# Differential attention: the turned difference goes into the bank of the pair's second exponentials, and the scores rotate over four banks

### What does this kernel compute?

```python
def _L1_attn_ref(x, w_q12, w_k12, w_v, lambda_q1, ...):
    q1, q2 = jnp.split(x @ w_q12, 2, axis=-1)
    k1, k2 = jnp.split(x @ w_k12, 2, axis=-1)
    v = x @ w_v
    attn1 = jnp.einsum('bqd,bkd->bqk', q1, k1) * scale
    attn2 = jnp.einsum('bqd,bkd->bqk', q2, k2) * scale
    diff = softmax(attn1) - lam_full * softmax(attn2)
    out = jnp.einsum('bqk,bkd->bqd', diff, v)
    rms = jnp.sqrt(jnp.mean(out * out, axis=-1, keepdims=True) + EPS)
    return out / rms * (1.0 - LAMBDA_INIT)
x = x + _L1_attn_ref(xn, ...) + _L1_ffn_ref(xn, ...)
```

### What was edited?

The scores rotate over four banks (1 to 4). The turned difference of a pair is written over the pair's second exponentials, in their bank, and copied out from there. A score item that reuses the bank of an odd one now waits for that copy, and one that reuses the bank of an even one waits for its exponential, four items back. Bank 1 alone for the turn, and the wait of a turn for the copy before it, are gone. The turn's planned time moves from 2t + 4.3 to 2t + 3.5 steps on all engines that have it as an item (TensorE and ScalarE).

```diff
         for t in range(NT):
             yield t0 + (2 * t + 2.6) * step, ("c", b, t)
-            yield t0 + (2 * t + 4.3) * step, ("T", b, t)
+            yield t0 + (2 * t + 3.5) * step, ("T", b, t)
             yield t0 + (2 * t + 5.5) * step, ("w", b, t)
...
+        def score_bank(b, u):
+            return bank[1 + (D_PLAN.nth("s", "s", b, u) - 1) % 4][:]
...
 # VectorE: row maximum and difference
-                v.tensor_reduce(dmx[:, u:u + 1], bank[2 + (n - 1) % 3][:], X, ALU.max, negate=True).then_inc(D_mx, 1)
+                v.tensor_reduce(dmx[:, u:u + 1], score_bank(b, u), X, ALU.max, negate=True).then_inc(D_mx, 1)
...
-                second = bank[2 + (D_PLAN.nth("s", "s", b, u + 1) - 1) % 3][:]
-                v.scalar_tensor_tensor(out=pr_[:, t, :], in0=second, scalar=dco[:, t % 2:t % 2 + 1],
+                v.scalar_tensor_tensor(out=pr_[:, t, :], in0=score_bank(b, u + 1), scalar=dco[:, t % 2:t % 2 + 1],
...
 # ScalarE: exponential and copy of the turned difference
-                scores = bank[2 + (n - 1) % 3][:]
+                scores = score_bank(b, u)
...
-                a.copy(dfT[:, t % 2, :], bank[1][:]).then_inc(D_te, 1)
+                a.copy(dfT[:, t % 2, :], score_bank(b, 2 * t + 1)).then_inc(D_te, 1)
...
 # TensorE: scores and turn
-                old = D_PLAN.back("s", ("s", b, u), 3)
+                old = D_PLAN.back("s", ("s", b, u), 4)
                 if old and old[2] % 2:
-                    pe.wait_ge(D_df, D_PLAN.nth("c", "c", old[1], old[2] // 2))
+                    pe.wait_ge(D_te, D_PLAN.nth("T", "T", old[1], old[2] // 2))
                 elif old:
-                    pe.wait_ge(D_ex, n - 3)
+                    pe.wait_ge(D_ex, n - 4)
...
-                t_.matmul(bank[2 + (n - 1) % 3][:], qk[:, b % 2, h, t * P:(t + 1) * P], qk[:, b % 2, 2 + h, :], start=True,
+                t_.matmul(score_bank(b, u), qk[:, b % 2, h, t * P:(t + 1) * P], qk[:, b % 2, 2 + h, :], start=True,
                           stop=True).then_inc(D_sf, 1)
...
                 pe.wait_ge(D_df, n)
-                if n > 1:
-                    pe.wait_ge(D_te, n - 1)
                 for m in range(NT):
-                    ins = t_.transpose(bank[1][:, m * P:(m + 1) * P], pr_[:, t, m * P:(m + 1) * P], ident[:])
+                    ins = t_.transpose(score_bank(b, 2 * t + 1)[:, m * P:(m + 1) * P], pr_[:, t, m * P:(m + 1) * P], ident[:])
```

### What did one profiled run look like?

One profiled execution on the slowest core, in us unless ns is written; L12 is line 12 of the kernel. 1 busy time (PEld: TensorE's weight loads), 2 busy tenths in 40 slices (PEclk: granted clock), 3 DMA queues, 4 the chain that ended last, 5 costly groups with the idle time before them and its releaser, 6 DMA issues.

```text
span 1112.4 us, 20698 instructions
## 1 busy us (share of the span) xinstructions
PE 921.2 (83%) x6587; PEld 618.4 (56%) x6624; DVE 727.3 (65%) x1512; ACT 623.2 (56%) x1123; POOL 568.5 (51%) x643
## 2 busy tenths in 40 slices
PE   7488879988999899899999757566789885999990
PEld 4266654476555455455555344344556554998880
DVE  6688861026777677677677368999847683546456
ACT  6466654513887687687777546234468663343420
POOL 3300019270666575566632218699404772778772
PEclk9899999999999999999999969679879897999995
DMA  5011111343101010010100099000011112133229
GB/s 140 1 76 76 75 77 57 133 144 112 30 21 31 21 30 20 21 30 20 30 20 20 1 153 267 28 1 1 0 39 33 51 31 81 60 95 90 72 68 270
DMA packets 75567, 70.23 MB, mean 63 GB/s; under 512 B 6706, under 2 KB 68604, under 8 KB 73440
## 3 DMA queue, kind: packets, MB, share of 16 engines
q1 hardware_dynamic: 65120, 59.84, 19.5%
q0 software_dynamic: 4608, 6.64, 2.0%
q10 hardware_dynamic: 5760, 2.70, 0.9%
HBM read 32.04 MB, written 31.60 MB: 57 GB/s over the span
## 4 chain that ended last, share of the span: by engine, by line
PE 31%; DVE 18%; POOL 10%; issue 9%; DMA 2%; ACT 2%; SPq 1%; DVEq 0%; ACTq 0%; POOLq 0%
PE banks L1977 6%; PE banks L1949 5%; PE banks L1963 5%; POOL y_dram L974 4%; PE banks L2003 3%; DVE B_mneg L1149 2%; PE banks L1951 2%; PE banks L2111 2%; DVE D_dmx L1255 2%; DVE D_sc L1281 1%; PE banks L2016 1%; DVE banks L1304 1%; POOL rows_dram L929 1%; SPq L728 1%; POOL x L950 1%
## 5 line engine op out<-in xcount | busy, mean ns | idle before, releaser
L1149 DVE TENSOR_REDUCE B_mneg<-banks 128x2 f32<-128x256 f32 (+3 forms) x256 | 208.5, 824 | 78.8 <-PE banks L1951 70.3
L1621 ACT ACTIVATE B_pt<-banks 128x1024 f32<-128x1024 f32 (+3 forms) x256 | 178.7, 708 | 74.3 <-PE banks L1963 70.1
L790 POOL TENSOR_SCALAR_AFFINE_SELECT B_pt<-B_pt 128x512 f32<-128x512 f32 x128 | 81.2, 635 | 172.7 <-ACT B_pt L1621 163.7
L1949 PE MATMUL banks<-B_kp,B_qt 128*128 128x128 bf16 (+3 forms) x507 | 125.1, 300 | 1.8 <-DVE B_mneg L1149 0.6
L1963 PE MATMUL banks<-B_qt,B_kp 128*128 128x256 bf16 (+3 forms) x480 | 105.4, 297 | 12.7 <-issue 5.8
L1951 PE MATMUL banks<-B_mask_q,B_identb 128*128 128x128 bf16 x512 | 102.1, 220 | 0.7 <-issue 0.6
L1977 PE MATMUL banks<-B_pt,B_vp 128*32 128x512 f32 (+3 forms) x1024 | 96.0, 447 | 1.5 <-ACT B_ot L1627 0.7
L1765 ACT ACTIVATE F_gh<-banks 128x512 f32<-128x512 f32 (+1 forms) x96 | 50.0, 526 | 84.0 <-PE banks L2181 79.7
L929 POOL DMA_INDIRECT rows_dram<-F_xs,F_rowi x64 | 62.6, 978 | 64.4 <-ACT F_xs L1721 45.2
L974 POOL DMA_INDIRECT y_dram<-F_yo,F_ide x70 | 70.8, 1012 | 41.5 <-issue 19.2
L2111 PE MATMUL banks<-D_qk 128*128 128x512 f32 x128 | 75.5, 674 | 19.3 <-DVE D_pr L1266 19.3
(11 more groups left out here) (285 smaller groups left out, 2196.6 us busy)
## 6 DMA issues: line engine op xcount, KB each, us to landing
comb_dram<-C_comb SPq DMA_DIRECT2D x8, 1024.0 KB, 3.9
C_cst<-comb_dram SPq DMA_DIRECT2D x8, 1024.0 KB, 5.0
B_kp<-B_kt SPq DMA_DIRECT2D x64, 128.0 KB, 2.4
rows_dram<-D_zeros SPq DMA_DIRECT2D x8, 650.0 KB, 15.0
F_xe<-rows_dram SPq DMA_DIRECT2D x8, 650.0 KB, 3.9
C_w<-w_in SPq DMA_DIRECT2D x16, 256.0 KB, 3.0
y_dram<-D_zeros SPq DMA_DIRECT2D x2, 2048.0 KB, 17.1
F_gw<-mw_in SPq DMA_DIRECT2D x16, 256.0 KB, 2.8
```

The source lines that it names most:

```text
L790: g.affine_select(out=w, in_=w, compare_op=ALU.is_ge, fill=0.0, base=0, pattern=[[0, G], [1, P]], channel_multiplier=-1).then_inc(B_md, 1)
L1149: v.tensor_reduce(mneg[:, g % 2, qt, 2 * hp:2 * hp + 2], banks2[pair_of_banks(item)][:, :, 0:(qt + 1) * P], X, ALU.max, negate=True).then_ ...
L1621: a.activation(pt[:, 2 * hp:2 * hp + 2, PT_AT[kt]:PT_AT[kt] + w], banks2[pair_of_banks(item)][:, :, 0:w], ACT.Exp).then_inc(B_ex, 1)
L1949: t_.matmul(dst, qt1[:, g % 2, hp, qt * P:(qt + 1) * P], kp[:, g % NG, hp, h, 0:(qt + 1) * P], start=True, stop=False)
```

### What were the times without the change?

| what | before |
|---|---|
| median of 3 runs | 1119.3 us (1111.78 to 1123.1) |
| the profiled execution: its time, its span | 1114.16 us, 1112.4 us |
| mean granted TensorE clock | 0.935 |
| busy: TensorE, VectorE, ScalarE, GpSimd | 921.2, 727.3, 623.2, 568.5 us |
| scores (L2111) | 128 matmuls, first at 683.3, last at 916.4 us |
| turn of the difference (L2120) | 128 transposes, first at 705.1, last at 920.9 us |

### What did the forecast say?

The stage's first half was taken as VectorE-bound, with TensorE fullest later and the router's path to the end. At most 2.4 us won and 5.4 lost, taken as net 0 to +1 on 1119.3, gave 1119.5 us, range 1109 to 1129.

### What happened to the run time?

The kernel now needs 1.1% more time.

| | before | changed |
|---|---|---|
| median | 1118.46 us (10 runs) | 1129.44 us (10 runs, 1124.08 to 1134.68) |
| ratio, 95% interval | | 1.0113 [1.0082, 1.0145] |
| profiled execution: time, span | 1114.16, 1112.4 us | 1125.69, 1123.9 us |
| mean granted TensorE clock | 0.935 | 0.937 |

The kernel is slower by 1.1%. The granted clock (0.937 against 0.935) and the busy times (TensorE 919.4 us against 921.2, VectorE 726.8 against 727.3) are nearly the same, so the time went into waits. The ratio is recorded with its interval over all runs and is not the quotient of the two medians, which is 1.0098 here.

The account below looks back on a forecast made before the run.

Parts of the forecast that it names:

- the price of the new order: On TensorE, scores 2t+4 come after the turn, 0.60 us later; up to 5.4 us lost over nine delays.
- TensorE would still wait for the difference, now at the turn: Second attention, 795 to 925 us: scores' waits behind the difference, 4.5 us in 4 times, should reappear at the turn.
- The delay of the scores was 0.60 us, the turn: On TensorE, scores 2t+4 come after the turn and so start 0.60 us later.
- Nine delays where VectorE already waited, 5.4 us at most: Where VectorE waited for scores (15.2 us in 9 times), nine delays of 0.60 us add 5.4 us, less where hidden.
- A gain of 2.4 us from the weighing's wait: The earlier turn makes the weighing wait less for the copy: at most 2.4 us won on that stretch.
- Scores 2t+5 wait for the copy: On TensorE, scores 2t+5 need the copy of the turned difference done, a copy of 0.58 us.
- The copy ahead of exponential 2t+3 as the strongest way to slower: It holds TensorE up 0.58 us in 32 pairs: 19 us, 1138 us, mostly hidden; slower by over 1%: chance 0.12.
- The path to the end goes through router and scatters: Late in the stage, the way to the end runs through the router's small VectorE operations and last scatters, both untouched.

### Why was the prediction wrong?

The forecast was 1119.5 us, no change, and the kernel became 1.1% slower. The step that failed is the price of the new order: it counted only the turn (the transpose of the difference, 0.60 us) as put ahead of the scores, and not the weighing of the tile before (the product with the values, 0.89 us), which went ahead of them too.

The main cause: on TensorE the turn was put ahead of scores 2t+4, and those scores feed a maximum that VectorE takes ahead of its next difference. Turn (0.66 us) and weighing (0.89 us) so came into a loop from one difference to the next; at the start of the last batch a pair took 4.36 us instead of 3.13. The larger part is the weighing: moved behind the scores, with the turn left early, it gave back 11.0 of the 17.0 us by which the last difference was late. With the old three banks and only the turn's planned time moved, the kernel took 1130.14 us, 1.0131 [1.0099, 1.0164] of the kernel before, as slow as the full change at 1.0113 [1.0082, 1.0145]. With the four banks and the turn at its old time (earlier for the last turn of three batches) it took 1117.85 us, ratio 1.0028 [0.9999, 1.0056]. So the order makes the loss, and the banks are worth nothing that can be told from zero. (The kernel before ran beside each of them again, at medians of 1118.46 us beside the full change, 1114.24 us beside these two and the late copy, and 1113.74 us beside the other runs told here; so it is the ratios that compare.)

Point by point:

- **TensorE would still wait for the difference, now at the turn.** The place was right. But the prediction took the wait to be merely renamed, and it grew: 26.2 us of TensorE idle behind the difference before, 58.6 after.
- **The delay of the scores was 0.60 us, the turn.** This term failed. The weighing of the tile before stands at 2(t-1) + 5.5 = 2t + 3.5 steps, the very time that the turn was moved to, and in the sorted order it comes behind the turn and ahead of the scores. Its copy is done long before, and it used to run while the difference was being made. After the change it waits behind the turn and then holds up the scores. Moving only the weighing behind the scores brought 1119.76 us, ratio 1.0027 [0.9997, 1.0058], and cut that pair from 4.36 to 3.48 us. What is left there belongs to the early turn: VectorE's waits for scores were 23.8 us, 5.7 more than before, which is near the 5.4 us that the prediction had added up for the turn, though it had meant one stretch and not the whole stage. TensorE's idle time behind the difference hardly changed (54.3 us), so it isn't the waiting as such that costs, but what must come after it. No run has the early turn with the weighing ahead of it.
- **Nine delays where VectorE already waited, 5.4 us at most.** This bound failed, by the size of a delay and by the stretch, and less by the number. In the stretch it was taken from (795 to 925 us) VectorE waited 10 times instead of 9, but 27.3 us instead of 15.2. Over the whole stage it waited 15 times instead of 12, and 36.8 us instead of 18.1, that is 2.5 us a time instead of 1.5. By the 16th of 32 differences the drift was already 7.19 us. With the turns of only the first four of eight batches put back, the kernel took 1120.07 us, ratio 1.0054 [1.002, 1.0087], and 5.1 of the 11.7 us came back in the trace, so the first half, where VectorE is the fullest engine most of the time, hid no more than a part.
- **A gain of 2.4 us from the weighing's wait.** The wait went, the gain did not come. The weighing's own lateness does not seem to cost: moved later still, behind the scores, it made the kernel faster, not slower.
- **Scores 2t+5 wait for the copy.** Named, and small as long as the copy is early (0.3 us). With the turn late and four banks it is 27.3 us, in place of the 19.3 us that the scores waited for the difference with three banks; that this is why the fourth bank won nothing fits these waits and was not tested by itself.
- **The copy ahead of exponential 2t+3 as the strongest way to slower.** Wrong culprit: with the copy alone put back behind the exponential the kernel took 1136.23 us, ratio 1.0193 [1.015, 1.0235], and with the copy left early but the weighing behind the scores most of the loss was gone.
- **The path to the end goes through router and scatters.** Right before the change, wrong after it. The rows that the scatters write did arrive 7.09 us later (938.80 against 931.71), but they no longer set the end. The last batch's attention, off the path before with 5.27 us to spare, had its last difference 17.00 us later (936.57 against 919.57) and came onto it: output, squares, square root, and only then VectorE's first copy for the experts. What is left of 17.00 behind the slack is 11.73 us, the loss of the stage. With the turns of the last batch alone put back the kernel took 1123.94 us, ratio 1.007 [1.0043, 1.0097], an interval that overlaps that of the full change.

The in-order behaviour has a sentence in the Trainium skill, "PSUM — Partial Sum Buffer", section "Engine vs sequencer instructions": the queues of ScalarE, VectorE and GpSimdE are strict FIFO, and TensorE's matrix multiplications start and complete in program order. This trace agrees: the weighing whose copy had ended at 915.34 us (914.76 + 0.58) started only at 920.78, behind the turn that waited for the difference of 919.48.

### What carries over to other kernels?

When an item that waits is moved ahead in an in-order queue, list all that stands between it and the next item another engine needs, ready work included, and then follow the loop back through the other engine's own order. The price of one delay is the sum of all that list (here 0.66 and 0.89 us), and it is paid along the whole stage, not only in the stretch whose waits were read. A further buffer can give freedom only if the order uses it, and the event that frees it may be a later one; here it exchanged 19.3 us of waits for the difference for 27.3 us of waits for the copy. Work just off the critical path has a slack in microseconds, and it should be set beside the delay that a change may pile up on it.

### What did the hardware show?

In the tail of the stage, the load of ScalarE's function table took 1.28 us, and the square root began right behind it: the last read of the squares ended at 941.91 us, the load ran from 941.93, the square root from 943.22. The Trainium skill, "ScalarE: Activation LUTs", section "What ACT_TABLE_LOAD costs", gives 1283 ns for the load and about 1380 ns more for a drain. The load agrees with this trace; no such drain shows here, and the measurement decides for this case. These 1.28 us lie on the path to the end only because the last batch's attention came onto it: in the kernel before the same load ran from 925.04 to 926.32 us, and the rows of the first expert were turned only at 931.70.
